# Attention and FFN block in one kernel: denominators taken a chunk earlier, a reordered last chunk, and moved weight work in the second chunk

## The edit

- `denominators` and `divide_one` leave the start of a step. They are done at the end of the step before it: TensorE between the last projection of y and `down(0)`, VectorE between `put_res(0)` and `put_res(1)`. `spread_den` follows behind the store. Their PSUM bank is that of the state (6, not 7).
- At a step's start VectorE has `put_q`, `put_k(0)`, `divide_q`, the taps, `put_k(1)` and `put_y`; TensorE has the numerators ahead of `gate_up(0)`, not behind `gate_up(1)`.
- The last chunk takes other banks and another order: both denominators behind `gate_up(2)`, `down(0)` ahead of the numerators of (b, 0), `down(1)` ahead of those of (b, 1), and on VectorE `divide_q(b, 0)` behind the last low half of hid.
- In the second chunk p's weights are split by the second keys, the first q's sum is there too, the state is kept one block earlier, and x's low half stands behind the fifth hid.
- `group_mask` is made by GpSimd at the start, by three additions.

```diff
--- before.py
+++ after.py
@@ -32,7 +32,7 @@
 
 D_BY_ACT = 4
 X_SPLIT = 4
-FIRST_X_SPLIT = 3
+FIRST_X_SPLIT = 4
 Y_SPLIT = (2, 3)
 Y_PROJECT = 4
 
@@ -57,6 +57,10 @@
     def at(b, c, per_step, k):
 
         return b * (CB * per_step) + (c * per_step + k)
+
+    def next_read(b, c):
+
+        return (b - 1, 1) if c == 0 else (b, 0)
 
     def side_of(b):
 
@@ -162,7 +166,7 @@
         def gate_bank(j):
             return 2 * ((j + 1) % 2)
         STATE = 6
-        DEN = 7
+        DEN = STATE
         NUM = [4, 5]
         MAX_BANK = [7, STATE, 7]
         SPREAD_COL = 2 * P
@@ -172,9 +176,9 @@
         DOWN = [gate_bank(J - 2), 7]
 
         LAST_DEN = [STATE, 7]
-        LAST_NUM = [[6, 7], [2, 3]]
-        LAST_WP = [[0, 1], [6, 7]]
-        LAST_DOWN = [4, 5]
+        LAST_NUM = [[4, 5], [2, 3]]
+        LAST_WP = [[0, 1], [4, 5]]
+        LAST_DOWN = [6, 7]
 
         def halves(bank):
             return ps[:, bank, :].rearrange("p (k n) -> p k n", k=2)
@@ -316,8 +320,6 @@
                 sp.dma_start(out_v[b * CB + c][:, tiles, :], out_sb[:, c, tiles, :]).then_inc(out_stored[c], 16)
 
             def step(b, c, attend, ahead):
-                if attend:
-                    spread_den(b - 1, c)
                 if not ahead:
                     spread_den(b, 0)
                     spread_den(b, 1)
@@ -333,6 +335,8 @@
                     turn_x(*((b, 1) if c == 0 else (b + 1, 0)))
                 if attend:
                     store(b - 1, c)
+                if ahead and (attend or c == 1):
+                    spread_den(*next_read(b, c))
                 if not (isinstance(b, int) and b == NB - 1):
 
                     sp.wait_ge(res_ready, at(b, c, 2, 2))
@@ -411,6 +415,13 @@
             pool.wait_ge(consts, 6)
             nc.gpsimd.affine_select(out=hm, in_=hm, compare_op=ALU.is_ge, fill=0.0, base=HD - 1,
                                     pattern=[[HD, HPB], [0, HD]], channel_multiplier=-1).then_inc(consts, 1)
+
+            pool.wait_ge(consts, 7)
+            for g in range(1, G):
+                if g > 1:
+                    pool.wait_ge(mask_made, g - 1)
+                nc.gpsimd.tensor_tensor(group_mask[:, :], head_mask[:, 0:GROUP] if g == 1 else group_mask[:, :],
+                                        head_mask[:, g * GROUP:(g + 1) * GROUP], ALU.add).then_inc(mask_made, 1)
 
             pool.wait_ge(ln_ready, 1)
             nc.gpsimd.tensor_tensor(rstd[:, 0, 0:2], var_eps[:, 0, 0:2], half[:, 0:2], ALU.pow).then_inc(first_rstd, 1)
@@ -629,6 +640,8 @@
                         act.wait_ge(xT_ready, at(b, c, 1, 0))
                         for k in range(KT):
                             middle_tap(*((b, 0) if c == 1 else (b - 1, 1)), k)
+                if past and not attend:
+                    high(p_w[0][:, :, :], w_raw["p"][:, :, :], "p", p_hi)
                 key_parts(0)
                 if not past:
                     high(u_w[0][:, 0, :], ffn_raw["u"][:, 0:HID], "u", gate_up_hi)
@@ -641,8 +654,6 @@
                 for j in range(J):
                     silu(j)
                     if past:
-                        if j == 2 and not attend:
-                            high(p_w[0][:, :, :], w_raw["p"][:, :, :], "p", p_hi)
                         if j >= 1:
                             hidden_high(j - 1)
                     elif j == 0:
@@ -660,9 +671,9 @@
                         hidden_high(3)
                     else:
                         hidden_high(j - 1)
-                    if attend and j == Y_SPLIT[0]:
+                    if attend and j == (Y_SPLIT[0] if ahead else 0):
                         y_high(b - 1, c, 0)
-                    if attend and j == Y_SPLIT[1]:
+                    if attend and j == (Y_SPLIT[1] if ahead else 1):
                         y_high(b - 1, c, 1)
                     if past and ahead and j == (X_SPLIT if attend else FIRST_X_SPLIT):
                         x_high(*((b, 1) if c == 0 else (b + 1, 0)))
@@ -974,9 +985,7 @@
                         return
                     if isinstance(b, int) and b == 0:
                         dve.wait_ge(consts, 7)
-                        nc.vector.tensor_reduce(group_mask[:, :], head_mask[:, :].rearrange("p (g n) -> p n g", n=GROUP),
-                                                AX.X, ALU.max).then_inc(mask_made, 1)
-                        dve.wait_ge(mask_made, 1)
+                        dve.wait_ge(mask_made, G - 1)
                     dve.wait_ge(acc_kept, at(b, c, 1, 0))
                     nc.vector.tensor_tensor(whole_acc[:, :, :], first_acc[:, :, :], acc, ALU.add).then_inc(acc_kept, 1)
                     dve.wait_ge(acc_kept, at(b, c, 1, 1))
@@ -1047,31 +1056,29 @@
                 if not attend:
                     stats(nb, ncx)
                     put_k(0)
+                    put_first_q()
+                    low(p_w[1][:, :, :], w_raw["p"][:, :, :], "p", p_w[0][:, :, :], p_hi, 1, p_lo)
                     put_k(1)
                 tap(pb, pc, 0, 0)
                 tap(pb, pc, 1, 0)
                 if attend and ahead:
                     stats(nb, ncx)
                 if attend:
-                    divide_one(b - 1, c, DEN)
+                    put_q(pb, pc)
                     put_k(0)
-                    put_q(pb, pc)
+                    divide_q(b - 1, c)
                 tap(pb, pc, 0, 2)
                 tap(pb, pc, 1, 2)
                 if attend:
                     put_k(1)
-                    divide_q(b - 1, c)
+                    put_y(b - 1, c, 0, NUM)
+                    put_y(b - 1, c, 1, NUM)
                 if ahead:
                     for j in range(J):
                         hidden(j)
-                        if j == 0 and not attend:
-                            put_first_q()
                         if j >= 1:
                             hidden_low(j - 1)
-                        if j == 1 and attend:
-                            put_y(b - 1, c, 0, NUM)
-                            put_y(b - 1, c, 1, NUM)
-                        if j == 3:
+                        if j == (3 if attend else 2):
                             put_state()
                         if attend and j == Y_SPLIT[0]:
                             y_low(b - 1, c, 0)
@@ -1086,45 +1093,43 @@
                     if attend:
                         output(b - 1, c, 0, WP)
                         output(b - 1, c, 1, WP)
-                    if not attend:
-                        low(p_w[1][:, :, :], w_raw["p"][:, :, :], "p", p_w[0][:, :, :], p_hi, 1, p_lo)
                     put_res(0, DOWN)
+                    if attend or c == 1:
+                        divide_one(*next_read(b, c), DEN)
                     put_res(1, DOWN)
                 else:
+                    put_q(b, c)
                     hidden(0)
                     put_state()
                     hidden(1)
                     hidden_low(0)
-                    put_y(b - 1, c, 0, NUM)
-                    put_y(b - 1, c, 1, NUM)
+                    y_low(b - 1, c, 0)
+                    y_low(b - 1, c, 1)
+                    divide_one(b, 0, LAST_DEN[0])
                     hidden(2)
                     hidden_low(1)
-                    put_q(b, c)
-                    divide_one(b, 0, LAST_DEN[0])
-                    y_low(b - 1, c, 0)
                     hidden(3)
                     hidden_low(2)
-                    y_low(b - 1, c, 1)
                     divide_one(b, 1, LAST_DEN[1])
                     hidden(4)
                     hidden_low(3)
-                    output(b - 1, c, 0, WP)
                     hidden(5)
                     hidden_low(4)
+                    hidden_low(5)
+                    divide_q(b, 0)
+                    output(b - 1, c, 0, WP)
                     output(b - 1, c, 1, WP)
-                    divide_q(b, 0)
-                    hidden_low(5)
+                    put_res(0, LAST_DOWN)
                     put_y(b, 0, 0, LAST_NUM[0])
                     put_y(b, 0, 1, LAST_NUM[0])
                     divide_q(b, 1)
-                    put_res(0, LAST_DOWN)
+                    put_res(1, LAST_DOWN)
                     put_y(b, 1, 0, LAST_NUM[1])
+                    put_y(b, 1, 1, LAST_NUM[1])
                     output(b, 0, 0, LAST_WP[0])
-                    put_y(b, 1, 1, LAST_NUM[1])
                     output(b, 0, 1, LAST_WP[0])
                     y_low(b, 1, 0)
                     y_low(b, 1, 1)
-                    put_res(1, LAST_DOWN)
                     output(b, 1, 0, LAST_WP[1])
                     last_output(LAST_WP[1])
 
@@ -1387,15 +1392,14 @@
                 if attend:
 
                     pe.wait_ge(res_ready, at(b, c - 1, 2, 2))
-                    denominators(b - 1, c, DEN)
                 project_kv(1)
                 project_q()
                 accumulate(0)
+                if attend:
+                    numerators(b - 1, c, NUM)
                 gate_up(0)
```

(26 more changed lines are left out.)

## What the kernel has to compute

```python
xn = _layernorm(x)
q, k, v = (split_heads(xn @ W.T) for W in (Wq, Wk, Wv))      # 16 heads of 16
q = elu(q) + 1.0; k = elu(k) + 1.0
kv_state = einsum('bhnd,bhne->bhde', k, v)                   # over all 1024 tokens
k_state = k.sum(axis=2)
attn_out = einsum('bhnd,bhde->bhne', q, kv_state)
denom = maximum(einsum('bhnd,bhd->bhn', q, k_state), 1e-06)
attn_out = attn_out / denom
local = xp[:, :-2] * conv_w[:, 0] + xp[:, 1:-1] * conv_w[:, 1] + xp[:, 2:] * conv_w[:, 2] + conv_b
attn = (attn_out + local) @ Wp.T + bp
ffn = (silu(xn @ wg.T) * (xn @ wu.T)) @ wd.T                 # hidden size 768, int weights / 127
out = x + attn + ffn
```

## The kernel as it stood

| | before |
|---|---|
| median of 3 runs | 501.0 us (500.54 to 501.62) |
| profiled execution, its own time | 500.8 us |
| its span | 499.2 us |
| PE busy | 475.8 us (95%) |
| DVE busy | 427.7 us (86%) |
| ACT busy | 348.3 us (70%) |
| POOL busy | 164.4 us (33%) |
| granted TensorE clock, mean | 0.993 |

### Its profile

The page is one execution under the profiler, slowest core; times in us unless marked ns, Lnnn a source line. Parts: engine busy times, 40 slices in busy tenths (PEclk is TensorE's granted clock), DMA queues, the critical chain, the costliest instruction groups (busy, mean ns, idle before and its releaser), DMA issues.

```text
span 499.2 us, 11007 instructions
## 1 busy us (share of the span) xinstructions
PE 475.8 (95%) x3957; PEld 264.5 (53%) x3957; DVE 427.7 (86%) x765; ACT 348.3 (70%) x537; POOL 164.4 (33%) x162
## 2 busy tenths in 40 slices
PE   7989899999999999999999999999999999999857
PEld 6545354746446374554637455464745546474335
DVE  5897898889888889988888998888899888887985
ACT  1877868677766777768677776767777686778731
POOL 4476034150502515052151504215150431510051
PEclk9999999999999999999999999999999999999979
DMA  8638426353444634435463443545344354441132
GB/s 288 208 43 171 59 70 128 99 139 60 128 86 127 128 86 133 77 99 112 126 126 84 126 76 102 116 126 126 84 128 72 100 121 126 86 85 43 32 96 85
DMA packets 78429, 53.76 MB, mean 108 GB/s; under 512 B 35008, under 2 KB 77888, under 8 KB 78400
## 3 DMA queue, kind: packets, MB, share of 16 engines
q1 hardware_dynamic: 68992, 44.06, 32.7%
q0 software_dynamic: 8448, 8.39, 11.3%
q10 hardware_dynamic: 960, 0.92, 0.5%
HBM read 20.32 MB, written 8.39 MB: 58 GB/s over the span
## 4 chain that ended last, share of the span: by engine, by line
PE 34%; issue 27%; DVE 24%; ACT 5%; POOL 5%; DMA 3%; SPq 1%; DVEq 1%; ACTq 0%; POOLq 0%
PE ps L1324 8%; PE ps L1305 6%; PE ps L1145 6%; PE ps L1314 6%; DVE local L935 4%; POOL xT L394 3%; DVE bn_raw L704 3%; PE ps L1250 3%; DVE k_sb L951 3%; DVE q_sb L965 2%; PE ps L1215 2%; DVE hl L1002 2%; DVE hid L996 2%; ACT local L547 1%; DMA xh<-xn_h 1%
## 5 line engine op out<-in xcount | busy, mean ns | idle before, releaser
L616 ACT ACTIVATE act_g<-ps,scales 128x512 f32<-128x512 f32 x96 | 65.8, 687 | 48.9 <-PE ps L1314 48.5
L996 DVE SCALAR_TENSOR_TENSOR hid<-act_g,scales,ps 128x512 f32<-128x512 f32 x96 | 71.2, 742 | 15.1 <-ACT act_g L616 13.7
L359 POOL TENSOR_SCALAR xn<-x_in,neg_mean,rstd 128x256 f32<-128x256 f32 x62 | 70.0, 1141 | 4.3 <-POOL rstd L366 4.2
L1002 DVE TENSOR_TENSOR hl<-hid,hh 128x512 f16<-128x512 f32 x96 | 67.1, 699 | 2.2 <-ACT hh L624 0.8
L624 ACT ACTIVATE hh<-hid 128x512 f16<-128x512 f32 x96 | 59.8, 623 | 10.0 <-DVE hid L996 9.8
L394 POOL TENSOR_TENSOR xT<-xh,xl 128x1024 f32<-128x1024 f16 x15 | 31.9, 2126 | 101.0 <-issue 86.7
L1305 PE MATMUL ps<-xh,g_wh 128*128 128x512 f16 x192 | 57.8, 382 | 1.1 <-DVE hid L996 1.0
L1305 PE MATMUL ps<-xh,u_wh 128*128 128x512 f16 x192 | 57.1, 379 | 0.0
L1314 PE MATMUL ps<-xl,g_wh 128*128 128x512 f16 x192 | 57.1, 379 | 0.0
L1314 PE MATMUL ps<-xl,u_wh 128*128 128x512 f16 x192 | 57.1, 379 | 0.0
L1324 PE MATMUL ps<-d_wh,hh 128*128 128x256 f16 x384 | 53.4, 276 | 2.3 <-DVE hid L996 2.3
(11 more groups left out here) (163 smaller groups left out, 918.2 us busy)
## 6 DMA issues: line engine op xcount, KB each, us to landing
xb<-bp_sb SPq DMA_DIRECT2D x16, 512.0 KB, 3.3
xb<-in_L_attn_x_dram POOLq DMA_DIRECT2D x16, 512.0 KB, 6.3
over_den<-rden SPq DMA_DIRECT2D x64, 128.0 KB, 2.7
x_in<-in_L_attn_x_dram SPq DMA_DIRECT2D x15, 512.0 KB, 4.0
out_dram<-out_sb SPq DMA_DIRECT2D x14, 512.0 KB, 2.9
wg_int<-in_L_ffn_w_gate_dram SPq DMA_DIRECT2D x1, 768.0 KB, 6.4
wu_int<-in_L_ffn_w_up_dram SPq DMA_DIRECT2D x1, 768.0 KB, 7.9
wd_int<-in_L_ffn_w_down_dram SPq DMA_DIRECT2D x1, 768.0 KB, 10.6
```

The source lines that it names most:

```text
L359: return nc.gpsimd.tensor_scalar(xn[:, i, :], x_in[:, c, i, :], neg_mean[:, c, i:i + 1], rstd[:, c, i:i + 1], ALU.add, ALU.mult)
L616: nc.scalar.activation(act_g[:, j % 2, :], ps[:, gate_bank(j), :], ACT.Silu, scale=silu_in).then_inc(silu_ready, 1)
L996: nc.vector.scalar_tensor_tensor(out=hid[:, j % 2, :], in0=act_g[:, j % 2, :], scalar=h_mul, in1=ps[:, gate_bank(j) + 1, :], op0=ALU.mult, ...
L1002: nc.vector.tensor_tensor(hl[:, j, :], hid[:, j % 2, :], hh[:, j, :], ALU.subtract).then_inc(hl_ready, 1)
```

## On the chip

New time over old: 0.9874, so faster.

| | before | after |
|---|---|---|
| median | 500.77 us (4 runs, 500.27 to 501.62) | 494.45 us (4 runs, 493.64 to 496.41) |
| ratio | | 0.9874, 95% interval 0.9849 to 0.9899 |
| profiled execution, its own time | 500.8 us | 496.41 us |
| its span | 499.2 us | 494.8 us |
| PE busy | 475.8 us | 475.8 us |

What follows compares the result with a forecast made beforehand. TensorE was taken to bound the kernel, busy for 475.8 of 499.2 us, so only its waits could be won. The terms summed to 501.0 - 4 - 1.5 - 4.5 = 491.0 us, range 487.5 to 496.5.

Steps and rivals of the forecast that it cites:

- 4 in the 13 steady chunks: Steps' starts: moving clamp and reciprocal behind the first residual wins some 4 of 4.5 us of key and query waits.
- 1.5 in the second chunk: Ahead of the second chunk's down product: the 1.55 us wait should go, a gain of 1.5 us.
- 4.5 in the last chunk: Last chunk, down product first: the tail, then bound by VectorE's y and outputs, ends about 4.5 us earlier.
- the second keys 0.5 us ahead of TensorE: Steps' starts: second keys ready about 0.5 us before TensorE, which itself comes 1 us later behind the numerators.
- the 5.48 us wait for the division of the queries: Last chunk: TensorE idles 5.48 us because the query division ends only at 481.3.
- a single wait of 2.4 us: Last chunk, down product first: an estimated 2.4 us wait for the outputs ahead of the numerators.
- the slow matmuls behind the 5.48 us idle stretch: Last chunk before the change: after the idle stretch TensorE runs 1.96 and 2.17 us on slow matmuls.
- The strongest way to the other side: Divided queries a microsecond late for the earlier numerators in 13 chunks: 491 + 13 = 504 us; chance of slower 0.06.

## Afterwards

### Why the prediction came out right, and which of its steps failed

The prediction was 491.0 us with a range of 487.5 to 496.5; 494.45 us was measured. It foresaw a gain of 10 us from three places (4 in the 13 steady chunks, 1.5 in the second chunk, 4.5 in the last chunk), and 6.3 us came, so the direction and the range held while two of the three terms were wrong, in opposite directions. That the time lies inside the range is in part luck: with the last chunk alone set right, by the 2.1 us that it was measured to cost, the sum would have been 491.0 + 4.5 + 2.1 = 497.6 us, outside the range, and only a steady gain 3.2 us larger than foreseen brought it back.

**The main cause of the 6.3 us: the reciprocals are taken a chunk ahead, and no longer stand ahead of the second keys in VectorE's order.** In each chunk VectorE clamped and inverted the denominators (0.42 and 1.75 us, 2.2 us with the gap between) before it made the keys that TensorE's second state sum waits for. With the denominators, the clamp and the reciprocal moved to the end of the chunk before and the old order kept otherwise, the 13 steady chunks took 374.3 us where they had taken 380.3. By the rows before, 4.8 of these 6.0 us were waits for the second keys, and 1.2 us, in two chunks, waits for the divided queries, where VectorE's division had itself waited 1.79 and 1.20 us for the DMA that spreads the reciprocals. The new order on top made it 373.1. This was foreseen in kind: the prediction said that the reciprocal stands in VectorE's way and counted the second keys 0.5 us ahead of TensorE after the change (they are 1.2 us ahead). The term of 4 us was too small: it measured 7.2 us. The failed step is that it counted only waits that the list of waits names (3.5 us for keys and 1.0 us for divided queries in the steady chunks). Two things are in no such list. In the chunks without a named wait the state sum still started 0.25 us late and not 0.10 us, and the listed waits leave out a little each, 1.5 us together; and each start of the f32 matmuls (32-column tiles) behind f16 ones (128 columns) costs 0.09 to 0.10 us, of which the new order has one less (1.2 us over 13 chunks). Whether the type or the tile makes that cost was not run. A table of chunk lengths, 28.94 and 29.5 us beside a sum of matmuls of 28.4 (28.68 less three such starts of 0.1), shows both.

**The new last chunk gives back, where a gain of 4.5 us was foreseen.** This step failed in its sign. With the last chunk alone put back to its old order, the kernel took 492.36 us, 2.1 us less than the changed one; in the profiled executions the stretch from the last query projection to the end went from 44.8 to 49.0 us. The two medians come from different sets of runs, but the traces agree in sign: 44.5 us with the old order put back, and 46.3, 47.8 and 49.0 us in three kernels with the new one. The prediction took the 5.48 us wait for the division of the queries as the one thing to remove, and estimated a single wait of 2.4 us, for outputs, in its place. That one came, at 1.93 us, and with it three more that the prediction gave no time: 2.42 us for the high half of the fifth hid (the gated hidden values), 1.06 us for a low half (VectorE's last two low halves took 2.88 us together, where one takes 0.68 us elsewhere; why stays open), and 2.86 us for the low half of the last y. The first was in plain sight: ScalarE has four taps of the convolution (1.51 and 1.32 us for each two) ahead of the silu that precedes that high half. In the old order TensorE asked for the half only behind its wait for the divided queries; the down product, put first, asks for it at about 466. The last is a matter of order: VectorE makes both y, then two outputs, then the low halves, and TensorE, whose second down product filled that time in the old order, has already done it. Idle time in the chunk is 8.75 us, against 7.48.

**The clock makes that worse in some executions.** The same last chunk took 46.3 us in a kernel whose steady chunks alone had the old order, and 49.0 us in the changed kernel's profiled execution, with idle sums of 9.2 and 8.8 us. The granted TensorE clock was 1.00 (2.4 GHz) from 470 to 475 and 0.66 from 475 to 480 in the first, and 0.50 (1.2 GHz) through both stretches and 0.69 from 485 to 490 in the second. The changed kernel's four runs spread as if by the same thing: 493.6 and 493.7 us at a mean clock of 0.996, 495.2 at 0.988 and 496.4 at 0.985. So in these traces the new order's own price is 1.8 us (46.3 against the old order's 44.5), and the low clock adds up to 2.7 us where it strikes. The prediction named the slow matmuls behind the 5.48 us idle stretch, and its sum has none for the new order; they came behind its shorter stretches too. The Trainium skill, in "TensorE: Matmul & The Clock Gate", section "What's actually happening", calls the slow matmuls at a kernel's start run-variable, since the monitor that sets the clock runs free of the kernel. Applied to the tail, the same instructions may come out at different times, and these traces agree (46.3, 47.8 and 49.0 us). What tips it to one or the other is not shown.

**The second chunk won the 1.5 us foreseen** (28.14 to 26.63 us), but less than a third of it by the reason that the change seems to be about. With the weight work, the first queries' sum and x's low half back in their old places it was 27.05 us. So those are worth 0.4 us. Of the other 1.1 us, 0.7 come from the denominators, whose matmuls (0.57 us, and 0.1 us for their late start) now lie in a gap of 1.55 us, and 0.4 us, as far as the rows tell, from VectorE's 0.37 us reduction that GpSimd's early additions replaced: the fifth hid came 0.4 us sooner without it. That last share was not run by itself.

**The strongest way to the other side came in one chunk only, at 0.2 us.** It was that the numerators, now earlier in the chunk, would wait for the divided queries, 13 us in all. In twelve of the 13 steady chunks they start directly behind the first state sum (0.39 us after its start, which is the sum's own length), and in the first of them 0.60 us after it. VectorE no longer waits for the DMA ahead of its division in any of them, since the reciprocals leave a chunk ahead. It was nearer than the sum suggests: the numerators come 4.1 us sooner in the chunk, not 3, and the divided queries are ready only 0.2 to 0.7 us ahead of them. The opposite test shows that the danger was real in the old place: when TensorE was only made to need the second keys later, and the reciprocals stayed at the chunk's start, the numerators waited 1.46 and 0.40 us in two chunks for a division that had waited 1.76 and 1.24 us for that DMA, and the kernel won 2.5 us of steady time where 7.2 were to be had.

### What to carry to other kernels

Where one engine is the limit and its chunks differ in length, tabulate start-to-start lengths first: 28.94 and 29.5 us beside the 28.68 that was reached held 7.2 us, of which the list of waits named 4.5. Take a long operation out of the owing engine's list (here by doing it a chunk earlier) rather than giving the waiting engine something else to do, which moved part of the wait from the keys to the divided queries. Here it also gave the DMA that carries the result its time. When the order of a tail is changed, walk every engine's list through it and not only the one wait that was largest: waits of 5.48, 1.34 and 0.18 us became four with a sum of 8.27 us.

### What the runs showed of the hardware

- A start of f32 matmuls in 32-column tiles behind f16 ones of 128 columns comes 0.09 to 0.10 us late, in the steady chunks of all kernels looked at, whether at state sums, numerators or denominators (where no data is waited for); the f32 numerators (32x32 tiles) behind the f32 state sum (128x32 tiles) have no such gap. Type and tile were not told apart.
- The same last chunk, with nearly the same idle stretches (9.2 and 8.8 us in all), ran from 470 to 475 us at a granted clock of 1.00 in one trace and 0.50 in another, and took 46.3 and 49.0 us. Four runs of the changed kernel lie up to 2.8 us apart, those with the lower mean clock (0.985 against 0.996) being the slower.
